# An experts' stage with its first tiles known by rank, a new order of the up products, and unrolled loops

## The edit

Four things, in all engines' programs:

1. The orders of `up` and of the attention part: `up` does all six 128-row products and then all six 64-row ones (in the first tile with the transposes of the second tile between them). In `soften_all`, `soften(1)` comes ahead of `normalise(0)`. `scores(3)` comes ahead of the last value product. In the last block, turns and attends of groups 2 and 3 come ahead of the first projection, and ScalarE copies the last attend's result ahead of the first row tile.
2. Tile j below 8 is the first tile of expert j: the tokens with rank below 128. Its list needs ranks alone, so eight lists (`first_lists`) are made first; the other 8 tiles are made by the counts as before (`nth_more`, `MORE`).
3. The first eight tiles use w1, w2 and b2 of a fixed expert where they lie: no copy of w1, no index. Tiles 8 to 15 are as before.
4. The experts' stage is unrolled on TensorE, ScalarE and VectorE. The clock-keeping transposes are 8 and 8 in place of 24 and 30, and none of the 6 of the last block. The last `at_slot` rows move from GpSimd to VectorE. GpSimd makes one early indirect gather of no further use ahead of the last block.

```diff
-FINAL = [("o", 0), ("gt", 0), ("o", 1), ("o", 2), ("gt", 1), ("gt", 2)]
+FINAL = [("o", 0), ("o", 1), ("gt", 0), ("o", 2), ("gt", 1), ("gt", 2)]
...
+            def first_lists(t0, t1):
+                for i in range(t0, t1):
+                    known = i < (NB - 1) * NT
+                    mm = pe.matmul(psum[:, IDS_BANK, 0:EXPERTS],
+                                   at_slot[:, i, :] if known else at_rank[:, i - (NB - 1) * NT, :],
+                                   in_first[:, i, :] if known else onehots[:, i, :],
+                                   start=(i == 0), stop=(i == NB * NT - 1))
+                if t1 == NB * NT:
+                    mm.then_inc(ids_full, 1)
...
                     attend_next(1)
+                    attend_next(2)
                     project_to(0)
-                    attend_next(2)
                     attend(3, b)
...
-                    keep_clock(6, TR_BANK)
+                    first_lists(0, (NB - 1) * NT)
...
                 ranks(b)
+                scores(3, b + 1)
                 next_values((3, 1))
-                scores(3, b + 1)
...
+            keep_clock(8, TR_BANK)
+            pe.wait_ge(at_rank_ready, 1)
+            first_lists((NB - 1) * NT, NB * NT)
+            pe.wait_ge(in_tile_ready, 1)
+            pe.wait_ge(ids_ready, 1)
+            for i in range(NB * NT):
+                mm = pe.matmul(psum[:, IDS_BANK, 0:MORE], at_slot[:, i, :], in_tile[:, i, :],
+                               start=(i == 0), stop=(i == NB * NT - 1))
+            mm.then_inc(ids_full, 1)
+            pe.wait_ge(w1_here, 16)
+            pe.wait_ge(w2_here, 16)
+            keep_clock(8, TR_BANK)
...
+            def up(j, between=None):
+                p2, w = j % 2, w1_of(j)
+                if j >= EXPERTS:
+                    pe.wait_ge(w1_ready, j - EXPERTS + 1)
                 pe.wait_ge(fx_ready, j + 2)
+                for c in range(FCH):
                     at = c // 2 * P
+                    pe.matmul(psum[:, 2 * p2 + c % 2, at:at + SLOT], w[:, c * P:(c + 1) * P], fxA[p2],
+                              start=(c < 2), stop=False)
+                if between is not None:
+                    between()
+                for c in range(FCH):
+                    at, half = c // 2 * P, slice(DB * (c % 2), DB * (c % 2 + 1))
+                    mm = pe.matmul(psum[:, 2 * p2 + c % 2, at:at + SLOT], w[half, FF + at:FF + at + P],
+                                   fxB[p2][half, :], start=False, stop=(c >= FCH - 2))
                 mm.then_inc(up_full, 1)
...
+            turn_x(0)
+            up(0, lambda: turn_x(1))
+            for j in range(FFT):
+                if j + 1 < FFT:
+                    up(j + 1)
+                if j + 2 < FFT:
+                    turn_x(j + 2)
+                down(j)
...
                     take_attended(2, b)
+                    take_attended(3, b)
                     take_rows(0)
-                    take_attended(3, b)
...
                 soften(0, b)
+                soften(1, b)
                 normalise(0, b)
-                soften(1, b)
...
                     choose_experts()
                     rank_tokens(b)
+                    slots_at(at_rank, rank).then_inc(at_rank_ready, 1)
+                    tiles_of_tokens(b)
+                    dve.wait_ge(ids_full, 1)
+                    dve.tensor_scalar(ids[:, 0:EXPERTS], psum[:, IDS_BANK, 0:EXPERTS], -1.0, float(TOKENS), ALU.mult,
+                                      ALU.add).then_inc(ids_ready, 1)
+                    slots_at(at_slot[:, b * NT:(b + 1) * NT, :], slot_f)
+                    dve.wait_ge(totals_full, 1)
```

More of the change, by code:

```diff
@@ L494, in ranks @@
                 pe.wait_ge(onehot_ready, b + 1)
-                dst = psum[:, SMALL_BANK, :]
+                dst, tiles = psum[:, SMALL_BANK, :], [onehots[:, b * NT + t, :] for t in range(NT)]
                 for t in range(NT):
@@ new lines, in up, with down @@
+                mm.then_inc(up_full, 1)
+            def down(j):
+                if j < EXPERTS:
+                    w = w2s[:, j:j + 1, :, :]
+                else:
+                    if j == EXPERTS:
+                        pe.wait_ge(tiles_ready, 1)
+                    e = pe.value_load(tile_expert[0:1, j - EXPERTS:j - EXPERTS + 1], min_val=0, max_val=EXPERTS - 1)
+                    w = w2s[:, bass.ds(e, 1), :, :]
+                if j > 0:
+                    pe.wait_ge(y_ready, j)
@@ L1046, in rank_tokens, with slots_at @@
-                    own(dve.tensor_tensor(place[:, :, :], place[:, :, :], onehots[:, b * NT:(b + 1) * NT, :], ALU.mult))
+                    if b < NB - 1:
+                        dve.tensor_tensor(filled[:, :], rk[0:TT, NT * EXPERTS:(NT + 1) * EXPERTS], filled[:, :],
+                                          ALU.add).then_inc(small_free, 1)
+                    own(dve.tensor_tensor(place[:, :, :], place[:, :, :], onehots[:, tiles, :], ALU.mult))
                     own(dve.tensor_reduce(rank[:, :], place[:, :, :], AX.X, ALU.add))
+                def slots_at(dst, slots):
+                    for t in range(NT):
+                        ins = dve.tensor_scalar(dst[:, t, :], iota[:, :], slots[:, t:t + 1], left[:, t:t + 1],
+                                                ALU.is_equal, ALU.mult)
+                    return ins
@@ L1048, in rank_tokens, with tiles_of_tokens @@
+                def tiles_of_tokens(b):
+                    tiles = slice(b * NT, (b + 1) * NT)
                     own(dve.tensor_tensor(over[:, :, :], rank[:, :].unsqueeze(2).to_broadcast([TT, NT, FULL]),
                                           bounds[:, 1:FULL + 1].unsqueeze(1).to_broadcast([TT, NT, FULL]), ALU.is_ge))
-                    tiles = slice(b * NT, (b + 1) * NT)
-                    own(dve.tensor_reduce(nth[:, tiles], over[:, :, :], AX.X, ALU.add))
-                    ins = dve.scalar_tensor_tensor(slot_f[:, :], nth[:, tiles], -float(SLOT), rank[:, :], ALU.mult, ALU.add)
@@ L1053, in rank_tokens @@
-                    if b == NB - 1:
-                        ins.then_inc(slot_ready, 1)
-                        return
-                    own(ins)
-                    for t in range(NT):
-                        ins = dve.tensor_scalar(at_slot[:, b * NT + t, :], iota[:, :], slot_f[:, t:t + 1],
-                                                left[:, t:t + 1], ALU.is_equal, ALU.mult)
-                    own(ins)
+                    own(dve.tensor_reduce(nth[:, tiles], over[:, :, :], AX.X, ALU.add))
@@ L1139, in finish @@
                 dve.wait_ge(yo_free, j + 1)
[L1140 removed]
+                dve.tensor_tensor(yo[j % 4], psum[:, Y_BANKS[j % 2], 0:D], res[j % 4], ALU.add).then_inc(y_ready, 1)
             dve.wait_ge(b2_here, 16)
[L1143 to L1154 removed]
+            take_x(0)
+            take_x(1)
+            for j in range(FFT):
+                if j + 2 < FFT:
+                    take_x(j + 2)
+                finish(j)
         @block.gpsimd
@@ L1175, in _ @@
             pool.memset(zeros[:, :], 0.0)
+            pool.memset(ids[:, :], 0)
             pool.iota(iota_i[:, :], pattern=[[1, SLOT]], base=0, channel_multiplier=0)
@@ L1224, in _ @@
                 body(b, False)
+            pool.indirect_dma_start(out=xg[3][:, 0:D], out_offset=None, in_=b_proj,
+                                    in_offset=bass.IndirectOffsetOnAxis(ap=ids[:, 0:1], axis=0)).then_inc(warm_here, 16)
+            pool.wait_ge(warm_here, 16)
             body(NB - 1, True)
-            pool.wait_ge(slot_ready, 1)
-            for t in range(NT):
-                ins = pool.tensor_scalar(at_slot[:, (NB - 1) * NT + t, :], iota[:, :], slot_f[:, t:t + 1],
-                                         left[:, t:t + 1], ALU.is_equal, ALU.mult)
-            ins.then_inc(at_slot_ready, 1)
             pool.wait_ge(inits_out, 16)
```

187 lines of the change are left out of this document (89 added, 98 removed).

## The program it belongs to

```python
h = tok(x)                                  # five 1x1 mixes, 16x16 patches, projection to 192
h = h + attn(layernorm(h))                  # 12 heads of 64, logits = q k^T * 8
# the experts' part, with xt = layernorm(h):
gates = softmax(xt @ gate_w + gate_b); expert_idx = argmax(gates)
for e in range(8):
    hid = gelu(xt @ w1[e] + b1[e], approximate=False)      # 192 -> 768
    y = hid @ w2[e] + b2[e]                                # 768 -> 192
    out = where(expert_idx == e, y, out)
h = h + out
```

## Baseline

| | us |
|---|---|
| median of 3 runs (lowest to highest) | 298.41 (297.48 to 299.12) |
| the profiled execution | 296.83 |
| its span, first to last instruction | 295.1 |
| TensorE matmuls busy / weight loads busy | 270.5 / 243.8 |
| VectorE / ScalarE / POOL busy | 133.0 / 127.2 / 63.9 |

### Its profile

One profiled execution on the slowest core, in us unless ns is written; L12 is line 12 of the kernel. 1 busy time (PEld: TensorE's weight loads), 2 busy tenths in 40 slices (PEclk: granted clock), 3 DMA queues, 4 the chain that ended last, 5 costly groups with the idle time before them and its releaser, 6 DMA issues.

```text
span 295.1 us, 9448 instructions
## 1 busy us (share of the span) xinstructions
PE 270.5 (92%) x3858; PEld 243.8 (83%) x3859; DVE 133.0 (45%) x434; ACT 127.2 (43%) x362; POOL 63.9 (22%) x105
## 2 busy tenths in 40 slices
PE   7957989999999999999999987598999999999991
PEld 7937978899879999799998777496888888898890
DVE  6986067442575742774625742353223232232210
ACT  3463543634452725526444432304746355364330
POOL 2750001212002121012120001136052442533112
PEclk9985999999999999999999979869999999999998
DMA  6929900021950302000020000204012121121000
GB/s 247 286 59 429 413 22 2 13 114 51 420 234 4 125 0 60 4 2 4 2 62 3 2 4 2 60 0 130 7 53 67 40 55 58 47 48 42 10 0 0
DMA packets 5169, 23.47 MB, mean 80 GB/s; under 512 B 1383, under 2 KB 2675, under 8 KB 4878
## 3 DMA queue, kind: packets, MB, share of 16 engines
q1 hardware_dynamic: 3038, 18.48, 17.2%
q0 software_dynamic: 1792, 4.04, 5.0%
q10 hardware_dynamic: 304, 0.44, 0.5%
HBM read 20.30 MB, written 3.34 MB: 80 GB/s over the span
## 4 chain that ended last, share of the span: by engine, by line
PE 84%; DVE 6%; ACT 3%; issue 3%; POOL 1%; DMA 1%; POOLq 0%; DVEq 0%; ACTq 0%
PE psum L403 19%; PE psum L681 11%; PE psum L665 9%; PE psum L473 9%; PE psum L669 7%; PE psum L388 6%; PE psum L448 5%; PE psum L462 4%; PE psum L511 4%; PE psum L434 2%; PE psum L535 2%; PE psum L653 1%; PE psum L522 1%; DVE kT L943 1%; PE psum L396 1%
## 5 line engine op out<-in xcount | busy, mean ns | idle before, releaser
L862 ACT ACTIVATE kT<-psum,late 128x128 f32<-128x128 f32 x96 | 26.5, 375 | 43.8 <-PE psum L669 43.8
L403 PE MATMUL psum<-xn_hi,wq_parts 128*128 128x288 f32 x144 | 36.6, 324 | 3.0 <-DVE late_r L916 3.0
L1194 POOL TENSOR_SCALAR veps<-mv 96x1 f32<-96x1 f32 x24 | 5.3, 219 | 148.4 <-DVE mv L896 148.2
L681 PE MATMUL psum<-w2s,kT 128*128 x192 | 33.8, 327 | 0.0
L665 PE MATMUL psum<-qT,late 128*128 128x128 f32 x192 | 32.6, 292 | 0.0
L681 PEld LDWEIGHTS psum<-w2s,kT 128*128 128x128 f32 x192 | 30.8, 190 | 0.1
L403 PEld LDWEIGHTS psum<-xn_hi,wq_parts 128*128 128x128 f32 x144 | 26.4, 204 | 3.3 <-issue 3.3
L665 PEld LDWEIGHTS psum<-qT,late 128*128 128x128 f32 x192 | 25.8, 190 | 4.0
L403 PE MATMUL psum<-late_r,wq_parts 128*128 128x288 f32 x96 | 29.0, 310 | 0.0
L473 PE MATMUL psum<-wo,oT 128*96 128x192 f32 x144 | 27.3, 342 | 1.7 <-ACT oT L775 1.7
L403 PE MATMUL psum<-wq_parts,xn_hi 128*100 128x384 f32 x96 | 28.4, 350 | 0.0
(11 more groups left out here) (133 smaller groups left out, 473.5 us busy)
## 6 DMA issues: line engine op xcount, KB each, us to landing
w1s<-w_b SPq DMA_DIRECT2D x1, 4632.0 KB, 16.5
w2s<-w SPq DMA_DIRECT2D x1, 4608.0 KB, 15.7
xb<-xT SPq DMA_DIRECT2D x4, 864.0 KB, 4.5
token_table<-rows SPq DMA_DIRECT2D x3, 432.0 KB, 3.2
late<-w_proj SPq DMA_DIRECT2D x1, 960.0 KB, 4.9
b2s<-b SPq DMA_DIRECT2D x1, 768.0 KB, 17.8
wq_in<-w_qkv SPq DMA_DIRECT2D x1, 640.0 KB, 9.7
wo<-w_out SPq DMA_DIRECT2D x1, 576.0 KB
```

The source lines that it names most:

```text
L403: mm = pe.matmul(dst, lhsT, rhs, start=(i == 0), stop=(i == len(parts) - 1))
L681: mm = pe.matmul(psum[:, Y_BANKS[i % 2], 0:D], hidT[i % 2][:, c * P:(c + 1) * P], w2s[:, bass.ds(e, 1), c, :], start=(c == 0), stop=(c == ...
L862: ge = act.activation(hidT[p2][:, c * P:(c + 1) * P], psum[:, 2 * p2 + c % 2, c // 2 * P:(c // 2 + 1) * P], ACT.Gelu, bias=w1_tile[i][:, U ...
```

## Timing with the edit

New time over old: 0.9378, so faster.

| | before | changed |
|---|---|---|
| median of 4 runs, us (lowest to highest) | 298.76 (297.48 to 300.83) | 281.25 (278.56 to 285.88) |
| ratio, 95% interval | | 0.9378 (0.9269 to 0.9486) |
| profiled execution / span, us | 296.83 / 295.1 | 279.9 / 277.9 |
| mean granted clock of TensorE | 0.961 | 0.947 |

279.6 us was forecast, in 276.0 to 286.0: 18.8 us less, against 17.2 in the spans.

What follows compares the result with a forecast made beforehand. TensorE was taken as the bound, busy in almost every slice, so time could come only from shorter TensorE work or its holes. Savings of 13.0 + 2.3 + 2.1 + 1.4 = 18.8 turn 298.41 into 279.6 us, range 276.0 to 286.0.

Steps and rivals of the forecast that it cites:

- Order in `up`: Experts' stage: grouping 128-row and 64-row instructions saves 0.81 us a tile, 13.0 us over 16 tiles.
- the rival at 286.8: In `up`, 64-row halves do not stay paired: 5.8 us saved in place of 13.0; chance 0.09.
- The rule that matmuls keep program order: In the 64-row run of `up`: seven steps where six were counted, 1.7 us less gained; judged against by the trace.
- Soften and scores: Attention part: with `soften(1)` ahead of `normalise(0)`, all four stalls before a score product go, 2.3 us; bounds 1.5 and 2.3.
- Last block: New order of turns, attends and projections in the last attention block: gain 2.1 us, bounds 0.5 and 3.7.
- The supply of instructions: Experts' stage: unrolling adds 3 to 4 instruction packets of TensorE code; bounds 0 and 4 us, taken as 0.
- the sign of being right: Last block: the third projection would end some 2.5 us earlier relative to `attend(0)`.
- One-hots to `up`: From the one-hots' end to the first `up`: `up` begins after 10.0 us, gain 2.4, the turn waiting for transposes.
- The clock at the first `up`: Start of the experts' stage: 2 us of `up` at half pace, 1.0 us lost, leaving net 1.4 us.
- Tail, middle blocks and unrolling: After the last `down`, as before; middle blocks' added VectorE steps, zero, bounds -1.0 and 0; unrolling, 0, bounds 0 and 4.
- The clock's rival of 283.1: Last block and list stage: the low clock eats the new orders, so their gains give nothing, 283.1 us; chance 0.07.
- The slower rival: The experts' stage loses the full clock; 18.8 us lost when 38 us run low; chance 0.04, of it 0.03 slower.

Runs made afterwards that it cites:

- the filled version: The changed kernel with 14 more identity transposes between the first lists and the wait for in_tile: median 275.78 us, ratio 0.9225, span 274.2.
- the halves in a row: The changed kernel with the 64-row products of the even chunks first, those of the odd chunks after: median 284.76 us, ratio 0.9547.

## Afterwards

### Why the prediction was right, and where it was off

**Order in `up`: right.** 13.0 was forecast; 12.6 alone, and 12.2 within the changed kernel with a full clock (84.89 less 72.68 of the filled version). Twelve 128-row instructions took 1.34 and twelve 64-row ones 0.87, where 1.32 and 0.84 were worked out. The choice made there, that halves stay paired beyond the four of the earlier trace rows, held, and the rival at 286.8 fell. The rule that matmuls keep program order (the Trainium skill, "TensorE: Matmul & The Clock Gate", Step-by-step: what each phase is for) does not fit either. Seven steps of 0.11 and the change would be 0.97, and 0.87 was measured; with the halves in a row, the other half starts ahead of older work on the first.

**Soften and scores: right in kind, short by 1.0.** 2.5 forecast, 3.5 measured. By the starts of the score products, the stalls were 1.31 and 0.43 where the idle time read 1.24 and 0.36; that is 0.3. Another 0.4 came in the last block, where the earlier last score product let `attend(0)` start 0.97 sooner against block start, for 0.51 forecast. The rest, some 0.3 in the opening, I cannot place; the run with the old orders loses it again.

**Last block: wrong in size, and this step failed.** 1.95 of the 2.1 was to come between `attend(0)` and the one-hots; 0.26 came. What failed is the sentence that TensorE had 12.1 us of work there and the rest was waits and clock: I let six turns and attends stand in a row and asked who would be late next among engines and copies only. The supply of instructions had been bounded at 0 to 4 us for the unrolled stage alone and taken at 0, since the tenths of the blocks before are 9. A stall of 0.35 in block 0, in the trace I had, is too short for the tenths, and I did not look for it in the waits. The stall of 1.71 is the difference: without it the gain would have been 1.97. The third projection ended 0.5 us earlier relative to `attend(0)`, not the 2.5 that I had named as the sign of being right. The low stretch stayed, as taken. `take_o(2)` stood 0.3 us behind the second row's normalisation, where 0.1 was counted. The 2.1 itself was not the sum of its terms: 2.3 of waits and 0.15, less 0.1, are 2.35.

**One-hots to `up`: right**, 9.65 where 10.0 was forecast, the first turn released by TensorE's own transposes and not the gather, which shows when they are taken out. **The clock at the first `up`: right in kind**, 3.15 us low for 2 taken, 1.5 lost for 1.0.

**The others.** Tail, middle blocks and unrolling were taken at nothing and are at nothing: the tail 6.49, no new wait of a head product, no wait for ScalarE or a gather in the stage. No run isolates the early gather. The clock's rival of 283.1 did not come as put, though half of it did: the last block gave nearly nothing, but by the stall and not by the clock. The slower rival did not come: once risen, the clock was full to the last product of the stage (271.4).

The near miss of the sum hides errors of both signs: 1.0 too little in the attention, 1.7 too much in the last block, 1.3 in the stage with `up`.

### What to carry to other kernels

Where products of 128 rows and of 64-row halves mix, do all of one form and then all of the other, with the two halves alternating; count the changes of form in the timeline and price them at what one costs there. Before a reorder that puts the shortest instructions in a long row, count instructions per microsecond, not only work: a stall with no releaser, some 1.5 us behind an instruction packet's end, may be the supply of code. Look for short ones in the kernel you have: they tell where there is no reserve. After cutting work on TensorE ahead of a dense stage, read the granted clock at the first dense product.

### What the runs showed of the hardware

- A change from 128-row to 64-row products or back costs 0.20 us, two 0.40, with four, eight or twelve instructions between; alternating halves of 64 rows run at 0.055 us an instruction of 128 columns, against 0.11 on the full array or on one half. Six on one half and then six on the other take nine places of 0.11: the second half starts before the first is done.
- A row of turns and attends, each 48 instruction pairs of 36 columns, stopped TensorE in the middle of the fifth, for 1.06 to 1.71 us in five traces and 0.24 in a sixth, always until 1.4 to 1.6 us after the end of an instruction packet; twelve transposes or a projection ahead of it removed the stall.
- At the low clock from 186.8 to 200.3 eight transposes did not raise it; with 14 more in the same wait it was full at 191.7. In the last block and in block 0 a low stretch of some 3.4 us (6.9 in the run with the old attention order) comes in some executions and not in others of nearly the same code, and is worth 1.6 us where it meets a projection: a good part of the spread between runs.
